# The last chunk's y turns and output products through four idle PSUM banks, with bias and shared products ahead of them

## The diff under test

The last chunk leaves the table of side products. Its bias and shared products go into the two expert banks (`p_gu`) ahead of the last four turns of h and leave their sums open. Behind the last y step the turns of y alternate between the two scan input banks (`p_u`). Each turned block is multiplied by the gate, and its output products for all four token tiles are added to the open sums, while the next block is turned. ScalarE evicts the two banks, and GpSimd writes them as before.

```diff
         def kinds_of(c):
 
             kinds = set()
-            if c >= 1:
+            if 1 <= c < CHUNKS:
                 kinds.add("post")
             if 0 <= c < CHUNKS:
                 kinds.add("own")
...
                 add_tile(2 * q)
                 add_tile(2 * q + 1)
 
+            def add_last_out(half):
+                pool.wait_ge(S["last_out"], half + 1)
+                pool.wait_ge(S["added0"], 16 * adds_before_out[CHUNKS - 1, half])
+                first = (CHUNKS - 1) * T + 2 * half * P
+                target = io["out"][first:first + 2 * P, :].rearrange("(t p) d -> p t d", p=P)
+                pool.dma_start(target, o_tok[half], accum_op=ALU.add).then_inc(S["added0"], 16)
+
             def add_odd_sum():
                 pool.wait_ge(S["added0"], 16 * adds_before_odd)
                 pool.wait_ge(S["added1"], 16 * adds[1])
...
                 spread_some(n)
                 beside(table, c, s, 2)
             add_odd_sum()
-            add_out(0)(CHUNKS - 1)
-            add_out(1)(CHUNKS - 1)
+            add_last_out(0)
+            add_last_out(1)
 
         @block.scalar
         def _(act):
...
                         make_uT(n + 1, t)
                     make_decay(n + 1, 0)
                     make_decay(n + 1, 1)
-            for s, place_no in sorted(table):
-                beside(table, CHUNKS, s, place_no)
+            for half in range(2):
+                act.wait_ge(S["last_filled"], half + 1)
+                if half == 0:
+                    act.wait_ge(S["du"], 2 * CHUNKS)
+                    act.wait_ge(S["added0"], 16 * (adds_before_out[CHUNKS - 2, 1] + 1))
+                act.activation(scratch[:, half, :], p_gu[half][:, :], ACT.Copy).then_inc(S["last_out"], 1)
 
         @block.vector
         def _(dve):
...
                 beside(table, c, s, 3)
             for t in range(TT):
                 add_y(ALL_STEPS - 1, t)
-            for s, place_no in sorted(table):
-                beside(table, CHUNKS, s, place_no)
+            for g in range(G):
+                dve.wait_ge(S["last_yT"], g + 1)
+                dve.tensor_tensor(z_gate[:, g, :], p_u[g % 2][:, :], z_gate[:, g, :], ALU.mult).then_inc(S["last_z"], 1)
 
         @block.tensor
         def _(pe):
...
                     if j == 1:
                         mm.then_inc(S["filled"], 1)
                 return work
+
+            def begin_last_out():
+
+                last = CHUNKS - 1
+                pe.wait_ge(S["hid"], PAIRS)
+                pe.wait_ge(S["got"], turn["sh_up", last] + 1)
+                for t in range(TT):
+                    out, mine = p_gu[t // 2][:, t % 2 * DM:(t % 2 + 1) * DM], slice(t * P, (t + 1) * P)
+                    pe.matmul(out, wT[last % 2][:, mine], down_b[:, :], start=(t % 2 == 0), stop=False,
+                              skip_group_check=True)
+                    pe.matmul(out, shared_hid[:, mine], shared_w[:, GU_COLS:GU_COLS + DM], start=False, stop=False,
+                              skip_group_check=True)
+
+            def turn_last_y(g):
+                for t in range(TT):
+                    mm = pe.transpose(p_u[g % 2][:, t * P:(t + 1) * P], y[(CHUNKS - 1) % 2][:, t, g * P:(g + 1) * P],
+                                      ident[:, :])
+                mm.then_inc(S["last_yT"], 1)
+
+            def last_out(g):
+                pe.wait_ge(S["last_z"], g + 1)
+                for t in range(TT):
+                    mm = pe.matmul(p_gu[t // 2][:, t % 2 * DM:(t % 2 + 1) * DM], z_gate[:, g, t * P:(t + 1) * P],
+                                   out_w[:, g, :], start=False, stop=(g == G - 1 and t % 2 == 1), skip_group_check=True)
+                    if g == G - 1 and t % 2 == 1:
+                        mm.then_inc(S["last_filled"], 1)
 
             def in_proj(name, m, k):
                 def work(tgt):
...
                 if more and not within:
                     turn_u(n + 1, 0)
                     turn_u(n + 1, 1)
+            begin_last_out()
             for t in range(TT):
                 turn_h(ALL_STEPS - 1, t)
-            for s, place_no in sorted(table):
-                beside(table, CHUNKS, s, place_no)
+            for g in range(G):
+                if g == 0:
+                    pe.wait_ge(S["y"], TT * ALL_STEPS)
+                wait(pe, S["last_z"], g - 1)
+                turn_last_y(g)
+                if g >= 1:
+                    last_out(g - 1)
+            last_out(G - 1)
 
 
 def kernel(**inputs):
```

More of the change, by code:

```diff
@@ L228, in build_program @@
             uT u decay scan hT y h_kept
-            x_turned xgT gu gate_tanh gated hid down y_rows""".split()
+            last_yT last_z last_filled last_out x_turned xgT gu gate_tanh gated hid down y_rows""".split()
         S = {n: sem("s_" + n) for n in names}
```

## The program it belongs to

```python
xn = layernorm(x)
# Mamba: 512 inner channels, 16 states
xz = xn @ in_proj_w.T;  x_in, z = split(xz)
x_in = silu(causal_conv(x_in));  delta, B, C = ...
h = exp(delta * A) * h + delta * B * x_in      # along the 1024 tokens
y = sum_over_states(h * C) + D * x_in
mamba = (y * silu(z)) @ out_proj_w.T           # 512 -> 256
# experts: 32 of them, 8 a token, and a shared one
shared = (silu(xn @ Wg_s + bg_s) * (xn @ Wu_s + bu_s)) @ Wd_s + bd_s
routed = sum_e(w[e] * expert_e(xn)) + sum_e(w[e] * bd[e])
out = x + mamba + shared + routed
```

## The kernel as it stood

| | |
|---|---|
| device time, median of three runs | 1936.9 us |
| the profiled execution: its time, its span | 1935.57 us, 1933.5 us |
| TensorE, VectorE, ScalarE, GpSimd busy | 85%, 69%, 60%, 47% |
| last y step ends | 1900.98 us |
| gate product of the last chunk (VectorE, four) | 0.69 us each |
| eviction of an output half (ScalarE, two) | 0.60 us each, from 1917.79 and 1924.51 |
| writes of the two halves start | 1918.69 and 1925.40 us |

### Its profile

One profiled execution on the slowest core, in us unless ns is written; L12 is line 12 of the kernel. 1 busy time (PEld: TensorE's weight loads), 2 busy tenths in 40 slices (PEclk: granted clock), 3 DMA queues, 4 the chain that ended last, 5 costly groups with the idle time before them and its releaser, 6 DMA issues.

```text
span 1933.5 us, 30446 instructions
## 1 busy us (share of the span) xinstructions
PE 1634.1 (85%) x9804; PEld 1269.7 (66%) x9804; DVE 1328.2 (69%) x1894; ACT 1168.9 (60%) x2106; POOL 911.7 (47%) x790
## 2 busy tenths in 40 slices
PE   7873767585859898998989999799997998989975
PEld 4531544464546677877778777787777876778764
DVE  4644886678767856768567686667866677666793
ACT  1222775557556756667666676656776576665671
POOL 1123687877784434334444454444554344543420
PEclk9666988798979998999989999899998999999997
DMA  4337333343325666777767776687766776766770
GB/s 163 114 106 253 102 114 124 111 128 118 127 96 138 137 137 137 175 150 161 166 137 177 160 167 151 135 187 165 165 155 136 166 169 146 173 148 150 176 138 11
DMA packets 249547, 278.76 MB, mean 144 GB/s; under 512 B 99069, under 2 KB 201950, under 8 KB 248414
## 3 DMA queue, kind: packets, MB, share of 16 engines
q1 hardware_dynamic: 189214, 187.89, 35.8%
q0 software_dynamic: 60176, 88.94, 23.0%
HBM read 178.19 MB, written 107.05 MB: 148 GB/s over the span
## 4 chain that ended last, share of the span: by engine, by line
PE 32%; DMA 6%; issue 6%; DVE 5%; ACT 2%; POOL 2%; SPq 0%; POOLq 0%; DVEq 0%; ACTq 0%
PE p_gu L1417 7%; DMA out_y<-y_rows,token_of 5%; PE p_h L1380 4%; PE p_u L1390 4%; PE p_xd L1429 4%; DVE h L1113 3%; PE p_side L1275 2%; PE p_xd L1399 2%; PE p_side L1266 2%; PE p_gu L1409 2%; DVE y L1123 1%; PE p_side L1334 1%; DMA row_ring<-slot_store 1%; PE p_side L1242 1%; PE p_side L1314 1%
## 5 line engine op out<-in xcount | busy, mean ns | idle before, releaser
L543 POOL DMA_INDIRECT out_y<-y_rows,token_of x144 | 226.6, 1574 | 586.8 <-ACT y_rows L785 517.4
L1113 DVE TENSOR_TENSOR_SCAN h<-decay_sb,h_kept,p_u 128x512 f32<-128x512 f32 x256 | 321.5, 1271 | 142.8 <-PE p_u L1390 98.7
L1113 DVE TENSOR_TENSOR_SCAN h<-decay_sb,p_u 128x512 f32<-128x512 f32 x256 | 306.4, 1211 | 159.8 <-PE p_u L1390 103.3
L766 ACT ACTIVATE decay_sb<-delta,a_neg 128x512 f32<-128x512 f32 x512 | 364.8, 717 | 84.1 <-DVE h L1113 84.0
L1390 PE MATMUL p_u<-ident,u_area 128*128 128x128 f32 x2048 | 328.5, 286 | 103.0 <-DVE h L1113 75.9
L1390 PEld LDWEIGHTS p_u<-ident,u_area 128*128 128x128 f32 x2048 | 253.1, 147 | 193.5 <-DVE h L1113 71.7
L757 ACT ACTIVATE u_area<-du,bcT 128x512 f32<-128x512 f32 x512 | 356.9, 713 | 0.3
L1123 DVE SCALAR_TENSOR_TENSOR y<-p_h,bcT,y 128x512 f32<-128x512 f32 x512 | 354.6, 733 | 2.6 <-PE p_h L1380 2.1
L1380 PE MATMUL p_h<-ident,h 128*128 128x128 f32 x2048 | 311.8, 287 | 25.7 <-DVE y L1123 24.2
L1417 PE MATMUL p_gu<-area 128*128 128x128 f32 x2304 | 304.0, 282 | 0.0
L515 POOL DMA_INDIRECT slot_store<-row_ring,slot_of x256 | 258.4, 1009 | 75.2 <-issue 75.0
(11 more groups left out here) (172 smaller groups left out, 1824.7 us busy)
## 6 DMA issues: line engine op xcount, KB each, us to landing
area<-in_expert_w SPq DMA_DIRECT2D x288, 384.0 KB, 4.2
row_ring<-slot_store SPq DMA_DIRECT2D x144, 256.0 KB, 4.7
x_row<-row_store SPq DMA_DIRECT2D x8, 580.0 KB, 6.6
slot_store<-spare_row SPq DMA_DIRECT2D x1, 4640.0 KB, 18.2
row_ring<-row_store SPq DMA_DIRECT2D x8, 580.0 KB, 4.9
w_col<-slot_store SPq DMA_DIRECT2D x288, 0.5 KB
odd_sum<-spare_row SPq DMA_DIRECT2D x1, 4224.0 KB, 28.1
area<-in_x SPq DMA_DIRECT2D x8, 512.0 KB, 5.5
```

Of the source, the lines that this page charges most:

```text
L543: pool.indirect_dma_start((io["out"], odd_sum)[j][:, :], bass.IndirectOffsetOnAxis(ap=token_of[:, k, j:j + 1].bitcast(U32), axis=0), y_row ...
L766: act.activation(decay_sb[:, g % 2, :], delta[c % 2][:, g, :], ACT.Exp, scale=a_neg[:, s * G + g:s * G + g + 1])\
L1113: dve.tensor_tensor_scan(h[n % 2][:, g, :], decay_sb[:, g % 2, :], p_u[g % 2][:, :], initial, ALU.mult, ALU.add).then_inc(S["scan"], 1)
```

## On the chip

The edit hardly moved the run time (-0.31%).

The changed kernel takes 1929.25 us in the median of 22 runs (1925.39 to 1942.42), the kernel before 1937.77 us in 22 runs beside it. The ratio is 0.9969 with a 95% interval of 0.9956 to 0.9983: 0.31% or 6.0 us faster, between 3.3 and 8.5 us. (The medians lie 8.5 us apart and the means, 1931.24 and 1937.18, 5.9; the gain is read from the ratio.) The profiled execution took 1931.46 us, with a span of 1929.6 us.

A forecast was written before the change was run, and what follows sets the result against it. A serial tail through one PSUM bank was taken to set the end. Last y step near 1902.4, first half ready near 1911.8, writes at 1912.8 and 1917.5 instead of 1925.40: 7.9 us off 1936.9, about 1929, range 1924 to 1934.

The forecast's parts named there:

- The forecast of 1929 us: Whole kernel: 7.9 us off 1936.9, about 1929 us, range 1924 to 1934; faster 0.68, within 0.3% 0.27, slower 0.05.
- delay the last turns of h by 2: Ahead of the last turns of h: eight bias and shared products take 3.8 to 4.6 us, delaying these turns about 2.
- Turns, one gate product and output products: Behind the last y step: four turns, four sets of output products and one exposed gate product make about 10.2 us.
- The second write was to start 4.75 us after the first: At the end: the second write waits 4.45 us for the first's landing and some 0.3 of hand-over, starting at 1917.5.
- The step that failed: Ahead of the last turns of h: TensorE no longer idles, so it keeps the full clock, lost before at about 1898.
- The feared slower way: In the tail: early products at the low clock hold up the last turns by 7 us, giving 1942; slower 0.05.

## Looking back

### Why the prediction was right, and where its reason was wrong

Two words first: the early products are the eight bias and shared products that the change puts ahead of the last turns of h, and the tail runs from the end of the last turn of h of step 126 to the end of the span.

**The main cause is TensorE's clock in the last chunk's output work, which the four serial rounds of the kernel before lose and the change keeps.** With one bank, each of four turns of y was followed by a wait of 0.8 us for the gate product, and in all three traces with such rounds the granted clock fell to 0.50 (1.2 GHz) in or ahead of them and was at 0.50 for most of the first half's products. With these waits, and the one ahead of the last turns of h, filled with products that nobody reads, and nothing else changed, the clock stayed at 1.00, the tail went from 38.98 to 33.67 us, and the time ratio was 0.9967, against 0.9969 for the whole change. The mean granted clock of the whole span was 0.9215 over the 12 runs of this kernel and 0.9179 over 17 of the kernel before, so that more than one trace shows it. So 5.3 of the 7.8 us that the change takes off the tail, which is 31.18 us with it, come without any overlap; against a second trace of the kernel before, with a tail of 38.03 us, it is 4.4 of 6.9. The Trainium skill, page "TensorE: Matmul & The Clock Gate", section "A second HAM failure mode: psum-queue depth-cycling", says that short idles between groups of products, where they come often enough, can make the clock swing; the traces agree, by the rounds that fell to 0.50 and the filled ones that stayed at 1.00. Whether it is the idle time itself that loses the clock, or that such rounds hold turns alone, is not shown: the unread products changed both. Nor was a kernel run in which only the rounds are filled and the wait ahead of the last turns of h is not.

**The other 2.5 us are the banks' own.** Against the filled one-bank kernel, the way from the last y step to the first write is 9.60 instead of 12.91 us, since turns, gate products and output products overlap, and the second write follows after 5.13 instead of 6.71 us. Some 2.6 us of this go back, because the last turns of h start 4.86 instead of 2.22 us into the tail. In the times this part can't be seen: the intervals of 0.9967 and 0.9969 cover one another.

**The forecast of 1929 us was met, by a sum whose terms partly cancelled.** The median was 1929.25 us, and the ratio gives a gain of 6.0 us (3.3 to 8.5) where about 8 were forecast.
- The early products were to take 3.8 to 4.6 us and delay the last turns of h by 2. They took 5.0, eight times 0.63 from start to start, and the delay was 2.64.
- Turns, one gate product and output products were put at 10.2 us, though the durations named for them, 4 x 0.60, 4 x 1.89 and 0.7, add up to 10.7. They took 9.5 (from 1906.88 to the end of the last products at about 1916.4), because the durations of 0.60 and 1.89 run into one another: in the chain of the changed kernel a round of turn and products takes 0.44 and 1.73.
- The second write was to start 4.75 us after the first; it started 5.13 after, because its landing took 4.59 and the hand-over 0.5. That this wait is new on the path was right: with the two writes issued together, first write to end took 10.13 instead of 13.16 us. The Trainium skill, page "DMA: Bandwidth & Descriptors", section "Anatomy of one DMA — SWDGE (gpsimd) path", says that the semaphore comes only when the last byte is confirmed in memory; the trace agrees, as the second write was released 0.5 us after the first had landed.

**The step that failed is the reason for the clock.** The prediction said that TensorE keeps the full clock because the early products fill its idle time ahead of the last turns of h. They are not what keeps it. Left out altogether, the idle 2.2 us were back, the clock stayed at 1.00, and the tail was even shorter, 28.88 us. Put alone ahead of the one-bank kernel, they ran at the full clock, which then fell in the serial rounds; the tail was 39.73 us, the ratio 0.9998, no gain. And in one trace of the four-bank kernel, with only the second write's wait changed, the clock was low through the early products themselves, from 1895.2 to 1908.9. The four traces with four banks (the changed kernel, the early products behind the last turns of h, the early products left out, both writes at once) have one thing in common: from the first turn of y to the last output product the clock is 1.00. So it was luck that the number rested on a full clock and got one: in the traces the full clock came with the four banks, which the sum counted for their overlap alone, and the early products that were to keep it cost 2.3 us (31.18 less 28.88).

**What the early products gain** is by their place. Behind the last turns of h they lengthen the tail to 33.60 us, 2.4 more than ahead of them, and the ratio to the kernel before is 0.9985 (0.9967 to 1.0002). Part of that is a low clock in the last turns of that execution.

**The feared slower way was seen in half.** The prediction gave 1942 us for early products that run at the low clock, hold up the last turns of h by 7 us and leave the whole tail slow. In the trace with both writes issued at once they ran so: they took 9 us instead of 5, and the last turns began 6.8 us later in the tail than in the kernel before. But the clock was back at 1908.9, ahead of the first turn of y, and the tail was 33.28 us, still below 38.98, of which 3.0 us are the write's. The slowest run of the changed kernel took 1942.42 us, and its mean granted clock, 0.914, is the lowest of the 22 (0.914 to 0.924); in which part of the kernel it was low is not shown.

### What to carry to other kernels

Where a serial tail passes between TensorE and another engine, read the granted clock beside the chain: here four waits of 0.8 us, 3.2 us in all, went with 5.3 us lost to the clock. Before a pipeline over more banks is built, fill the waits with products that nobody reads; here that alone gave the whole gain that the times can show. And compare tails from a common event in both traces, since the spans of two executions differed by 3.9 us where the work had got 7.8 us shorter.

### What the runs showed that was not expected

The clock is not a property of the kernel alone: with the same instructions on TensorE, it fell at 1895.2 in the kernel with both writes at once and, up to the last output product, not at all in the changed kernel. A fully busy TensorE at 0.50 exists too: in the kernel with both writes at once it stood at 1.2 GHz from 1895.2 to 1908.9, while the engine was busy in nearly every microsecond. What brings it back there stays open. Nor is the tail the only place where it falls: ahead of it each of the eight traces has between 291 and 300 us at the low clock. So the trace of one tail needs the times of many runs beside it.

Where products of 33 and of 128 rows alternate, they came further apart than products of one kind: the eight early ones, of 256 columns each, started 0.63 us apart at the full clock, while four shared products in a row took 1.89 us in the filled kernel, 0.47 each. The reason is not shown.
